# Causal attention of a four-layer kernel: steps ordered by query chunk, in blocks of two

## Chip, cores, metric

The kernel runs on the 8 cores of one Trainium2 chip. All cores compute the first two layers for the whole batch (4 sequences of 1024 tokens, 128 wide) and share the last two. The metric is the device time of the slowest core in microseconds (us).

## What is computed

The reference has four layers, each of the form x = x + layernorm(f(layernorm(x))). The change touches the first, causal attention with 16 heads of 64 and rotary embedding:

```python
q, k, v = (einsum('btd,od->bto', x, w) for w in (wq, wk, wv))   # 16 heads of 64
q, k = apply_rotary_emb(q), apply_rotary_emb(k)
scores = einsum('bhid,bhjd->bhij', q, k) * 64 ** -0.5
scores = where(tril(ones), scores, -inf)
probs = softmax(scores)
out = einsum('bhij,bhjd->bhid', probs, v)
out = einsum('bto,do->btd', out.reshape(b, t, 1024), wo)
```

A gated FFN, a second attention and a mixture of experts follow.

## The kernel before

It is written engine by engine: each engine has its own program with explicit semaphores, and each runs strictly in the order written. TensorE is PE in the profile, VectorE DVE, ScalarE ACT, GpSimd POOL, and SyncE's DMA queue SP.

The first attention works on 32 pairs g of heads (8 pairs for each of 4 sequences), one after the other. For one pair:

- **Projection** (`project`, L430). Four matmuls, queries and keys for two chunks of 512 tokens, each into one of the two PSUM banks of `ms`. VectorE's `turn` applies the rotary embedding: for each a multiplication (L1268, `extra<-ms`), which frees the bank, a shuffle (L1340) and an addition, in `TURN_ORDER`: both multiplications of the queries, both shuffles, both additions, then the same for the keys. Projection and turning of pair g + 2 happen during pair g.
- **High and low parts.** Each of q and k is split into a rounded high part (ScalarE, `high_part`, L882, eight of them, at the places in `HIGH_AFTER`) and the rest (`query_low_parts` on VectorE, `key_low_parts` on GpSimd, L1128).
- **Maxima** (`max_scores`, L452 and the mask L455). 19 uses of the two `ms` banks, alternating, give rough scores; VectorE reduces each (L1378) and frees the bank. `maxima` (L463) turns the result, ScalarE negates it (`minus_maxima`, L907), and two DMAs (`max_rows`) write it as a row of the operand of the scores. Pair g + 1's maxima are made during pair g. Uses 0 to 5 belong to the first head; use 6 is the first of the second head and waits for six of the eight high parts.
- **Scores** (`scores`, L478 to L483). Two matmuls, and a mask on the diagonal, for a tile of 128 keys against the queries that see it, in `st` (one half of `st` per head). ScalarE exponentiates (`exponentials`, L935) into one of the four slots of `p0`.
- **Weighing** (`weigh`, L503). Values times exponentials, summed in `av`; the two heads use the two halves of the array, 64 columns each. ScalarE copies `av` out (`drain_av`).
- **Sums.** GpSimd adds the exponentials (`add_keys`, L1140 to L1148) into `psum_keys`, TensorE sums over the partitions (`sum_keys`, L517), ScalarE copies (`drain_sums`), DMAs bring the sums into rows, VectorE inverts them (`invert_sums`), DMAs spread the inverse, and VectorE scales the output (`scale_out`).
- **Values** (`values`, L438) of pair g + 1: 16 small matmuls into both banks of `ms`, copied by ScalarE.

A pair has 8 steps, one for each key tile kt. Step kt of TensorE issues the scores of kt + 1 for head 0, then head 1 (all queries from kt * 128 to 1023, in one or two chunks), with maxima matmuls strewn in as `MAX_IN_STEP` says (all 19 in steps 1 to 3), then weighs kt. Values and the sums of pair g - 1 follow step 0, the turn of the maxima follows step 4, the projections steps 4 to 6, and a batch's output projection (`project_out`, L530, 64 matmuls) ends the pairs with g % 8 of 1 and 2. In the pair with g % 8 = 4 VectorE normalises the next sequence, in the one after TensorE transposes it.

`take(k)` hands out bank k of `ms` and waits until its former user has let it go:

```python
def take(k, by=None):
    if release[k]:
        pe.wait_ge(*release[k])
```

Of the kernel before, what the change touches and what calls it, by code (L numbers as in the profile page):

```python
# [25 lines left out]
P = 128  # L26
# [3 lines left out]
CH = 512  # L30
# [33 lines left out]
MAX_IN_STEP = {1: (0, 7), 2: (7, 13), 3: (13, 19)}  # L64
MAX_POINTS = 6
TURN_MAXIMA = 4
# [71 lines left out]
def key_chunks(kt):  # L138

    return [(max(c * CH, kt * P), (c + 1) * CH) for c in range(kt // 4, 2)]  # L140


def block_program(nc, x_in, early, masks, late, rope, wl0, wffn, wmoe, out):
    with ExitStack() as ctx:
# [51 lines left out]
        p0 = cut(4096, 4 * T).rearrange("p (k t) -> p k t", k=4)  # L196
# [53 lines left out]
        st = ctx.enter_context(nc.psum_tensor("st", [P, 2, T], F32))  # L250
        av = ctx.enter_context(nc.psum_tensor("av", [P, T], F32))
# [25 lines left out]
        st_full, exps, weighed, added = sem("st_full"), sem("exps"), sem("weighed"), sem("added")  # L277
# [39 lines left out]
        def _(sp):  # L317
# [38 lines left out]
            for g in range(-1, ALL):  # L356
                if g > 0:
                    sums_to_rows(g - 1)
# [6 lines left out]
                if g > 0:  # L365
                    spread_inverses(g - 1)
# [4 lines left out]
            sums_to_rows(ALL - 1)  # L371
            spread_inverses(ALL - 1)
# [17 lines left out]
        def _(pe):  # L390
# [74 lines left out]
            def scores(g, kt, h, chunk):  # L465


                u, s, chunks = g % 2, 2 * TILES * g + 2 * kt + h, key_chunks(kt)
                if chunk >= len(chunks):
                    return  # L470
                a, z = chunks[chunk]
                if kt == 0 and h == 0 and chunk == 0:
# [3 lines left out]
                if s >= 2 and chunk == 0:  # L476
                    pe.wait_ge(exps, s - 1)
                nc.tensor.matmul(st[:, h, a:z], ops0[:, u, KA, h, kt * P:(kt + 1) * P],  # L478
                                 ops0[:, u, QA, h, a:z], start=True, stop=False)
                mm = nc.tensor.matmul(st[:, h, a:z], ops0[:, u, KB, h, kt * P:(kt + 1) * P],  # L480
                                      ops0[:, u, QB, h, a:z], start=False, stop=True)
                if a == kt * P:
                    mm = nc.tensor.matmul(st[:, h, a:a + P], ident_r[:], mask_st[:], start=False, stop=True,  # L483
                                          skip_group_check=True)
                if chunk == len(chunks) - 1:
                    mm.then_inc(st_full, 1)

            def weigh(g, kt, chunk):

                chunks = key_chunks(kt)  # L490
                if chunk >= len(chunks):
                    return
                a, z = chunks[chunk]
                c = a // CH
                if chunk == 0:
                    pe.wait_ge(exps, 2 * TILES * g + 2 * kt + 2)
                    if kt == 0:
                        pe.wait_ge(values_ready, 2 * (g + 1))
# [3 lines left out]
                for h in range(2):  # L502
                    mm = nc.tensor.matmul(av[h * C0:(h + 1) * C0, a:z], v0[:, g % 2, kt, h * C0:(h + 1) * C0],  # L503
                                          p0[:, (2 * kt + h) % 4, a:z], start=(kt == 0), stop=last, skip_group_check=True)

                if last:
                    mm.then_inc(av_full, 1)
                elif chunk == len(chunks) - 1:
                    mm.then_inc(weighed, 1)

            def sum_keys(g):

                pe.wait_ge(added, 2 * (TILES - 1) * (g + 1))
# [7 lines left out]
            def project_out(b, half):  # L521

                if half == 0:
                    pe.wait_ge(scaled, PAIRS * (b + 1))
# [9 lines left out]

            def pair(g):
                coming, further = g + 1 < ALL, g + 2 < ALL
                for kt in range(TILES):

                    first, last = MAX_IN_STEP.get(kt, (0, 0)) if coming else (0, 0)
                    points = [first + (last - first) * n // MAX_POINTS for n in range(MAX_POINTS + 1)]  # L540
                    for h in range(2):
                        for part in range(2):
                            if kt + 1 < TILES:
                                scores(g, kt + 1, h, part)
                            elif coming:
                                scores(g + 1, 0, h, part)
                            for n in range(points[2 * h + part], points[2 * h + part + 1]):
                                max_scores(g + 1, n)
                    for part in range(2):
                        weigh(g, kt, part)  # L550
                    for n in range(points[4], points[6]):
                        max_scores(g + 1, n)
                    if kt == 0 and coming:
                        values(g + 1)
                    if kt == 0 and g > 0:
                        sum_keys(g - 1)
                    if kt == TURN_MAXIMA and coming:
                        maxima(g + 1)
# [1236 lines left out]
```

## Time and profile before

| | us |
|---|---|
| median of 3 runs | 1721.79 (1719.78 to 1722.06) |
| the profiled execution | 1722.55 |
| its span on the slowest core (core 2) | 1720.7 |
| spans of the eight cores | 1712.3 to 1720.7 |
| TensorE busy | 1508.2 |
| VectorE busy | 1171.0 |
| GpSimd busy | 902.8 |
| ScalarE busy | 867.2 |

A row of a timeline or a group gives the line of the kernel, the engine, and the tile written and read. Matmuls are pipelined, and their ends are modelled; how fast TensorE goes is read from start to start. `x4` in the timeline counts the passes of full-precision matmuls, of which one instruction has two.

### The profile page before, as it was taken

What the parts mean: (1) busy time and instruction counts of PE and PEld (TensorE: products, weight loads), DVE (VectorE), ACT (ScalarE), POOL (GpSimd) and SP (SyncE); (2) the same over time, 40 slices, a digit from 0 to 9 for tenths busy, and PEclk for the clock granted to TensorE, in tenths of its full rate; (3) what the DMA queues carried; (4) which work ended last, traced back from release to release, by engine and by line L of the source; (5) the groups of instructions that cost most, each with busy time, mean ns of one, the idle gap of its engine ahead of it and who ended that gap; (6) DMA issues with size and microseconds to landing.
All of it is one profiled execution on the core that took longest, in us unless ns stands there. A gap on an engine that the chain in (4) does not pass through costs nothing.

```text
span 1720.7 us, 23434 instructions; the slowest of 8 cores (1712.3 to 1720.7 us)
## 1 busy us (share of the span) xinstructions
PE 1508.2 (88%) x8488; PEld 938.2 (55%) x8488; DVE 1171.0 (68%) x2212; ACT 867.2 (50%) x1206; POOL 902.8 (52%) x691
## 2 busy tenths in 40 slices
PE   3899999999999999999999999999978857999386
PEld 2555555556655555566555556655546524555255
DVE  5777777776787777777867777776346786554432
ACT  2456665556556655555665555566411134666132
POOL 4465666665666676566666666656713253331000
PEclk8999999999999999999999999999969877999788
DMA  3000000010000000100000010000104000000000
GB/s 99 5 16 21 18 23 18 18 31 18 18 19 18 23 18 19 30 19 18 18 23 18 18 31 18 18 18 19 40 13 137 1 0 1 1 2 2 0 1 6
DMA packets 15347, 35.98 MB, mean 21 GB/s; under 512 B 3392, under 2 KB 9216, under 8 KB 14848
## 3 DMA queue, kind: packets, MB, share of 16 engines
q1 hardware_dynamic: 15232, 34.49, 7.1%
q8 instruction: 67, 1.10, 0.3%
q14 instruction: 48, 0.39, 0.1%
HBM read 33.40 MB, written 0.52 MB: 20 GB/s over the span
## 4 chain that ended last, share of the span: by engine, by line
PE 63%; DVE 14%; ACT 12%; issue 6%; POOL 3%; DMA 1%; ACTq 0%; POOLq 0%; DVEq 0%
PE av L503 12%; PE ms L452 10%; PE st L478 7%; PE ms L430 7%; ACT parts L882 6%; PE st L480 6%; PE ms L530 4%; ACT area L935 3%; DVE mx L1378 2%; DVE area L1293 2%; PE ms L716 2%; PE st L825 2%; PE st L483 2%; PE ms L455 2%; PE av L835 2%
## 5 line engine op out<-in xcount | busy, mean ns | idle before, releaser
L935 ACT ACTIVATE area<-st 128x512 f32<-128x512 f32 (+7 forms) x512 | 330.0, 648 | 414.0 <-PE st L483 248.9
L1378 DVE TENSOR_REDUCE mx<-ms 128x1 f32<-128x512 f32 (+3 forms) x596 | 377.6, 661 | 228.2 <-PE ms L452 180.5
L1148 POOL TENSOR_TENSOR area<-area 128x384 f32<-128x384 f32 (+5 forms) x384 | 448.8, 1194 | 91.8 <-ACT area L935 89.6
L478 PE MATMUL st<-parts 128*128 128x512 f32 (+3 forms) x768 | 325.6, 424 | 16.7 <-ACT area L935 16.6
L503 PE MATMUL av<-area 128*64 128x512 f32 (+3 forms) x1536 | 304.4, 503 | 0.7 <-ACT area L935 0.7
L1128 POOL TENSOR_TENSOR parts<-area,parts 64x1024 fp32r<-64x1024 f32 x64 | 159.3, 2488 | 252.5 <-ACT parts L882 240.2
L882 ACT ACTIVATE parts<-area 64x1024 fp32r<-64x1024 f32 x256 | 270.5, 1057 | 16.2 <-DVE area L1268 10.1
L452 PE MATMUL ms<-parts 128*128 128x512 f32 (+1 forms) x755 | 248.4, 383 | 31.8 <-DVE mx L1378 22.6
L480 PE MATMUL st<-parts 128*128 128x512 f32 (+3 forms) x768 | 265.4, 346 | 0.0
L1119 POOL TENSOR_TENSOR rstd<-var,neghalf 128x8 f32<-128x8 f32 (+3 forms) x34 | 48.8, 1436 | 351.1 <-DVE var L1285 351.0
L452 PEld LDWEIGHTS ms<-parts 128*128 128x128 f32 x755 | 127.8, 189 | 148.7 <-issue 61.8
L478 PEld LDWEIGHTS st<-parts 128*128 128x128 f32 x768 | 144.8, 189 | 101.3 <-issue 52.4
L1268 DVE TENSOR_TENSOR extra<-ms,area 128x1024 f32<-128x1024 f32 x128 | 150.4, 1213 | 43.1 <-PE ms L430 42.0
L480 PEld LDWEIGHTS st<-parts 128*128 128x128 f32 x768 | 145.8, 190 | 29.9 <-issue 21.8
L430 PE MATMUL ms<-xT,w 128*128 128x512 f32 x256 | 136.4, 638 | 4.7 <-DVE extra L1268 2.3
L1141 POOL TENSOR_TENSOR area<-area 128x896 f32<-128x896 f32 x64 | 134.6, 2103 | 0.1
L503 PEld LDWEIGHTS av<-area 128*64 128x64 f32 x1536 | 85.3, 135 | 85.4 <-issue 62.1
L483 PE MATMUL st<-mask_st,ident_r 128*128 128x128 f32 x512 | 120.5, 235 | 0.0
L1562 DVE TENSOR_REDUCE mx<-ms 128x1 f32<-128x512 f32 x128 | 85.3, 688 | 34.9 <-PE ms L716 34.7
L483 PEld LDWEIGHTS st<-mask_st,ident_r 128*128 128x128 f32 x512 | 96.6, 189 | 5.5
L1268 DVE TENSOR_TENSOR parts<-area,parts 64x1024 fp32r<-64x1024 f32 x64 | 92.5, 1446 | 2.8 <-ACT parts L882 0.7
L882 ACT ACTIVATE area<-ms 128x512 f32<-128x512 f32 (+1 forms) x100 | 56.7, 594 | 67.1 <-PE ms L517 27.1
(167 smaller groups left out, 1957.0 us busy)
## 6 DMA issues: line engine op xcount, KB each, us to landing
area<-inverse SPq DMA_DIRECT2D x64, 256.0 KB, 3.9
w<-wl SPq DMA_DIRECT2D x32, 192.0 KB, 2.4
area<-wmoe SPq DMA_DIRECT2D x8, 514.0 KB, 13.1
sum_rows<-area SPq DMA_DIRECT2D x128, 2.0 KB
area<-late SPq DMA_DIRECT2D x1, 1622.5 KB, 8.3
x_all<-x_in SPq DMA_DIRECT2D x1, 1536.0 KB, 14.4
area<-rope SPq DMA_DIRECT2D x1, 1024.0 KB, 9.3
parts<-mrows SPq DMA_DIRECT2D x64, 4.0 KB
```

What stands on the lines that cost most here:

```text
L430: nc.tensor.matmul(take(j % 2), w0[:, kind, :], xT[:, batch_of(g) % 2, c * CH:(c + 1) * CH], start=True, stop=True).then_inc(full_dve, 1)
L452: mm = nc.tensor.matmul(to[:, k, :], ops0[:, u, QA, h, i * P:(i + 1) * P], ops0[:, u, KA, h, c * CH:c * CH + width], start=True, stop=True)
L478: nc.tensor.matmul(st[:, h, a:z], ops0[:, u, KA, h, kt * P:(kt + 1) * P], ops0[:, u, QA, h, a:z], start=True, stop=False)
L480: mm = nc.tensor.matmul(st[:, h, a:z], ops0[:, u, KB, h, kt * P:(kt + 1) * P], ops0[:, u, QB, h, a:z], start=False, stop=True)
L483: mm = nc.tensor.matmul(st[:, h, a:a + P], ident_r[:], mask_st[:], start=False, stop=True, skip_group_check=True)
L503: mm = nc.tensor.matmul(av[h * C0:(h + 1) * C0, a:z], v0[:, g % 2, kt, h * C0:(h + 1) * C0], p0[:, (2 * kt + h) % 4, a:z], start=(kt == 0) ...
L882: return nc.scalar.activation(dst, src, ACT.Copy)
L935: nc.scalar.activation(p0[:, (2 * kt + h) % 4, kt * P:T], st[:, h, kt * P:T], ACT.Exp, scale=SCALE0).then_inc(exps, 1)
L1128: nc.gpsimd.tensor_tensor(ops0[rows, u, KB, h, :], ks[rows], ops0[rows, u, KA, h, :].bitcast(F32), ALU.subtract).then_inc(klo_done, 1)
L1148: done = nc.gpsimd.tensor_tensor(total[:, cols], total[:, cols], p0[:, (2 * kt + h) % 4, cols], ALU.add)
L1268: return nc.vector.tensor_tensor(dst, a, b, op)
L1378: nc.vector.tensor_reduce(to, scores, AX.X, ALU.max).then_inc(*free)
```

## The change

The order of the steps becomes `STEPS0`: first the four key tiles of query chunk 0, then the eight of query chunk 1, 12 steps. A step holds both heads, side by side in one half of `st`, and one exponential covers both. Steps come in blocks of two: block m issues the scores of steps 2m + 2 and 2m + 3, with maxima matmuls after each head's part (`MAX_AT`, from block 1 to block 4), and then weighs steps 2m and 2m + 1.

What else moves:

- `values(g + 1)` opens a pair, ahead of block 0. `sum_keys(g)` follows block 1 and sums what GpSimd has by then: chunk 1 of pair g - 1 and chunk 0 of pair g. A last call stands behind the 32 pairs.
- The turn of the maxima and the four projections stand behind block 4, around the weighing of the last two steps, followed by the scores of the next pair's first two steps.
- On ScalarE the values' copies follow step 1, the copies of `av` (chunk 0) and of the sums follow step 5, and the high parts follow steps 3, 4, 6, 7 and 8.
- On GpSimd there are 10 adds and one copy a pair instead of 14 and two; low parts follow steps 3 and 6.
- On VectorE `scale_out` comes behind the maxima, in two halves that belong to two pairs.

```diff
-MAX_IN_STEP = {1: (0, 7), 2: (7, 13), 3: (13, 19)}
+STEPS0 = [(0, kt) for kt in range(CH // P)] + [(1, kt) for kt in range(TILES)]
+N0 = len(STEPS0)
+P_SLOTS = 4
+ADDS = N0 - 2
+ADDS_FOR = [1, 1, 2, 3, 4, 4, 5, 6, 7, 8, 9, 10]
+MAX_AT = {1: (0, 0, 0, 0, 2), 2: (1, 1, 1, 2, 2), 3: (2, 1, 1, 2, 2), 4: (1, 1, 0, 0, 0)}
+HIGH_AFTER = {3: (0, 1), 4: (2, 3), 6: (4, 5), 7: (6,), 8: (7,)}
-PROJECT_IN_STEP = {4: (0, 2), 5: (2, 3), 6: (3, 4)}
-HIGH_AFTER = {1: (0, 1), 2: (2, 3), 3: (4, 5), 4: (6, 7)}
...
             def sum_keys(g):
 
-                pe.wait_ge(added, 2 * (TILES - 1) * (g + 1))
+                pe.wait_ge(added, ADDS * g + (3 if g < ALL else 0))
...
+            def block(g, m, maxima_used):
+
+                for k in range(4):
+                    scores(g, 2 * m + 2 + k // 2, k % 2)
+                    for _ in range(MAX_AT.get(m, (0,) * 5)[k] if g + 1 < ALL else 0):
+                        max_scores(g + 1, next(maxima_used))
+                for n in (2 * m, 2 * m + 1):
+                    weigh(g, n)
+
             def pair(g):
...
+                coming, further, use = g + 1 < ALL, g + 2 < ALL, iter(range(len(max_uses())))
+                if coming:
+                    values(g + 1)
+                for m in range(N0 // 2 - 1):
+                    block(g, m, use)
+                    if m == 1:
+                        sum_keys(g)
+                    for _ in range(MAX_AT.get(m, (0,) * 5)[4] if coming else 0):
+                        max_scores(g + 1, next(use))
+                if coming:
+                    maxima(g + 1)
+                if g % PAIRS == PAIRS - 3 and batch_of(g) + 1 < B:
+                    transposed_x(batch_of(g) + 1)
+                for j in range(CHUNKS if further else 0):
+                    project(g + 2, j)
+                for n in (N0 - 2, N0 - 1):
+                    weigh(g, n)
+                for j in range(CHUNKS, 2 * CHUNKS if further else 0):
+                    project(g + 2, j)
+                if coming:
+                    for n in range(2):
+                        for h in range(2):
+                            scores(g + 1, n, h)
                 if g > PAIRS and g % PAIRS in (1, 2):
                     project_out(batch_of(g) - 1, g % PAIRS - 1)
...
             def pair(g):
                 coming = g + 1 < ALL
...
+                for n in range(N0):
+                    exponentials(g, n)
+                    if n == 1 and coming:
+                        values(g + 1)
+                    if n == 5:
+                        drain_av(g, 0)
+                        drain_sums(g)
+                    if coming:
+                        for k in HIGH_AFTER.get(n, ()):
+                            high_part(g + 1, k)
+                if coming:
+                    minus_maxima(g + 1)
+                if g % PAIRS == PAIRS - 3 and batch_of(g) + 1 < B:
+                    drain_x(batch_of(g) + 1)
+                drain_av(g, 1)
```

The order in which the engines' instructions stand shows two places. The first is TensorE's from the last two projections of a pair on (L430 before, L439 after; L438 and L447 are the values). Before, behind the fourth projection:

```order
L430 MATMUL ms<-xT,w 128x512
L478 MATMUL st<-parts 128x512
L480 MATMUL st<-parts 128x512
L483 MATMUL st<-mask_st,ident_r 128x128
L478 MATMUL st<-parts 128x512
L480 MATMUL st<-parts 128x512
L478 MATMUL st<-parts 128x512
L480 MATMUL st<-parts 128x512
L483 MATMUL st<-mask_st,ident_r 128x128
L478 MATMUL st<-parts 128x512
L480 MATMUL st<-parts 128x512
```

A weighing, the scores of key tile 1 (10 rows) and another weighing follow before the values. After the change, from the third and fourth projections (`x2`) to the values:

```order
L439 MATMUL ms<-xT,w 128x512 x2
L484 MATMUL st<-parts 128x512
L485 MATMUL st<-parts 128x512
L488 MATMUL st<-mask_st,ident_r 128x128
L484 MATMUL st<-parts 128x512
L485 MATMUL st<-parts 128x512
L488 MATMUL st<-mask_st,ident_r 128x128
L484 MATMUL st<-parts 128x384
L485 MATMUL st<-parts 128x384
L488 MATMUL st<-mask_st,ident_r 128x128
L484 MATMUL st<-parts 128x384
L485 MATMUL st<-parts 128x384
```

One mask follows, and then the values (L447, 8 instructions), which take the banks that the third and fourth projections filled. The second place is ScalarE's between the first exponentials and the middle of the pair. Before (L882 `parts<-area` is a high part, `area<-ms` a copy of values or sums, `area<-av` of the output):

```order
L935 ACTIVATE area<-st 128x1024
L882 ACTIVATE area<-av 128x512
L935 ACTIVATE area<-st 128x1024
L882 ACTIVATE parts<-area 64x1024 x2
L935 ACTIVATE area<-st 128x896
L882 ACTIVATE parts<-area 64x1024 x2
L882 ACTIVATE area<-ms 128x512 x3
L935 ACTIVATE area<-st 128x896
L882 ACTIVATE parts<-area 64x1024 x2
L935 ACTIVATE area<-st 128x768
L882 ACTIVATE parts<-area 64x1024 x2
```

After, from the exponential of step 3 (the first row) on:

```order
L935 ACTIVATE area<-st 128x2x128
L886 ACTIVATE parts<-area 64x1024 x2
L935 ACTIVATE area<-st 128x1024
L886 ACTIVATE parts<-area 64x1024 x2
L935 ACTIVATE area<-st 128x1024
L886 ACTIVATE area<-av 128x512
L886 ACTIVATE area<-ms 128x512
L935 ACTIVATE area<-st 128x1024
L886 ACTIVATE parts<-area 64x1024 x2
L935 ACTIVATE area<-st 128x1024
L886 ACTIVATE parts<-area 64x1024
```

The fifth and sixth high parts, which the second head's maxima need, stand behind the exponentials of steps 4 to 6 and both copies.

## Rows read from the trace of the kernel before

**Rows 1.** The page: the span, and each engine's busy time.

```profile
span 1720.7 us, 23434 instructions; the slowest of 8 cores (1712.3 to 1720.7 us)
PE 1508.2 (88%) x8488; PEld 938.2 (55%) x8488; DVE 1171.0 (68%) x2212; ACT 867.2 (50%) x1206; POOL 902.8 (52%) x691
```

**Rows 2.** Windows: length, busy time of each engine, PEclk, DMA share, GB/s.

```profile
57.20:1248.20 1191.00, 1124.11 (x6091) 699.13 (x6089) 872.23 (x1414) 682.42 (x952) 771.22 (x580) 1.00 0.08 21
```

**Rows 3.** Line L463 in three windows: count, durations, first and last start.

```profile
L463 PE MATMUL ms<-cst,mx x31: 277/278/278, 86.4 to 1218.3; 128*16 128x128 f32 x31
...
L463 PE MATMUL ms<-cst,mx x3: 278/278/278, 415.5 to 499.9; 128*16 128x128 f32 x3
...
L463 PE MATMUL ms<-cst,mx x3: 278/278/278, 537.0 to 611.6; 128*16 128x128 f32 x3
```

**Rows 4.** TensorE's timeline over one interval: start, us, line, tile, idle before.

```profile
647.99 1.88 PE L430 MATMUL ms<-xT,w 128*128 128x512 f32 x4
...
655.73 0.39 PE L480 MATMUL st<-parts 128*128 128x512 f32 x1
655.96 0.22 PE L483 MATMUL st<-mask_st,ident_r 128*128 128x128 f32 x1
656.02 0.44 PE L478 MATMUL st<-parts 128*128 128x512 f32 x1
...
658.68 0.45 PE L478 MATMUL st<-parts 128*128 128x384 f32 x1 [0.49 <-ACT area L935]
...
659.80 1.94 PE L503 MATMUL av<-area 128*64 128x512 f32 x8
661.67 2.05 PE L438 MATMUL ms<-w,xT 128*128 128x128 f32 x16
664.65 1.07 PE L517 MATMUL ms<-area,ones 128*32 128x512 f32 x8 [0.93 <-ACT area L882]
...
671.74 0.47 PE L452 MATMUL ms<-parts 128*128 128x512 f32 x1 [0.64 <-DVE mx L1378]
...
684.25 0.59 PE L430 MATMUL ms<-xT,w 128*128 128x512 f32 x1
```

**Rows 5.** VectorE's timeline behind that last projection.

```profile
683.20 0.93 DVE L1387 RECIPROCAL inv_rows<-sum_rows 16x128 f32<-16x128 f32 x1
685.48 2.35 DVE L1268 TENSOR_TENSOR extra<-ms,area 128x1024 f32<-128x1024 f32 x2 [1.34 <-PE ms L430]
...
690.48 2.34 DVE L1268 TENSOR_TENSOR extra<-ms,area 128x1024 f32<-128x1024 f32 x2
```

**Rows 6.** Groups by form, 660 to 1060 us: busy, mean ns, idle before.

```profile
L882 ACT ACTIVATE parts<-area 64x1024 fp32r<-64x1024 f32 x87 | 91.9, 1056 | 2.1
L1378 DVE TENSOR_REDUCE mx<-ms 128x1 f32<-128x512 f32 x130 | 87.7, 690 | 64.0 <-PE ms L452 58.3 <-PE ms L455 3.0
...
L1141 POOL TENSOR_TENSOR area<-area 128x896 f32<-128x896 f32 x22 | 46.2, 2102 | 0.0
...
L935 ACT ACTIVATE area<-st 128x1024 f32<-128x1024 f32 x20 | 20.5, 1023 | 24.0 <-PE st L480 24.0
...
L882 ACT ACTIVATE area<-av 128x512 f32<-128x512 f32 x20 | 11.9, 597 | 8.0 <-PE av L503 8.0
```

**Rows 7.** An output projection on TensorE and what VectorE does behind it.

```profile
729.48 7.41 PE L530 MATMUL ms<-cst,area 128*128 128x128 f32 x64
...
736.93 0.89 DVE L1279 BATCH_NORM_STATS2 stats<-ms 128x6 f32<-128x128 f32 x4 [5.42 <-PE ms L530]
...
738.46 1.12 DVE L1401 TENSOR_SCALAR y<-ms,mv 128x128 f32<-128x128 f32 x4
```

**Rows 8.** TensorE's idle times of over 1 us, and a window's clock.

```profile
51.49 0.37 PE L463 MATMUL ms<-cst,mx 128*16 128x128 f32 x1 [2.67 <-DVE mx L1268]
...
1236.76 0.33 PE L478 MATMUL st<-parts 128*128 128x128 f32 x1 [1.16 <-ACT area L935]
...
50.30:57.10 6.80, 5.61 (x8) 2.13 (x9) 3.93 (x7) 0.27 (x1) 0.00 (x0) 0.50 0.01 1
```

More of the change, by code:

```diff
@@ L135, with step_cols @@
 MAX_HEADS = [next(n for n, (tiles, _) in enumerate(max_uses()) if tiles[0][0] == h) for h in range(2)]
-def key_chunks(kt):
-    return [(max(c * CH, kt * P), (c + 1) * CH) for c in range(kt // 4, 2)]
+def step_cols(n):
+    c, kt = STEPS0[n]
+    return max(c * CH, kt * P), (c + 1) * CH
 def block_program(nc, x_in, early, masks, late, rope, wl0, wffn, wmoe, out):
@@ L463, in maxima, with scores @@
                 nc.tensor.transpose(to[0:2 * TILES, 0:P], mx[:, 0, :], at["ident"]).then_inc(full_act, 1)
[L465 to L472, printed above, removed]
+            def scores(g, n, h):
+                u, s, kt, (a, z) = g % 2, N0 * g + n, STEPS0[n][1], step_cols(n)
+                if n == 0 and h == 0:
                     pe.wait_ge(hi_done, 8 * (g + 1))
@@ L533, in project_out @@
                 mm.then_inc(full_dve, 1)
-            def pair(g):
[L536 to L558, printed above, removed]
-                    if kt == TURN_MAXIMA and g % PAIRS == PAIRS - 3 and batch_of(g) + 1 < B:
-                        transposed_x(batch_of(g) + 1)
-                    if further:
-                        for j in range(*PROJECT_IN_STEP.get(kt, (0, 0))):
-                            project(g + 2, j)
@@ L579, in _ @@
             pe.wait_ge(ops_prepared, 1)
-            for h in range(2):
-                for part in range(2):
-                    scores(0, 0, h, part)
+            for n in range(2):
+                for h in range(2):
+                    scores(0, n, h)
             for g in range(ALL):
@@ L968, in _ @@
                 pair(g)
[L969 to L970 removed]
+            drain_sums(ALL)
             done = Tally(ms_act)
@@ L1113, in _ @@
         def _(pool):
-            own, var_done = Tally(pool_own), Tally(var_ready)
+            own, var_done, adds = Tally(pool_own), Tally(var_ready), Tally(added)
             low, high = slice(0, 64), slice(64, P)
@@ L1123, in key_low_parts @@
                 u, rows = g % 2, (low, high)[h]
-                if g > 0 and (g > 1 or h > 0):
-                    pool.wait_ge(added, 2 * (TILES - 1) * (g - 1) + 2 * h)
+                if adds.seen() > 0:
+                    pool.wait_ge(added, adds.seen())
                 pool.wait_ge(hi_done, 8 * g + 4 + 2 * h)
@@ L1170, in _ @@
             for g in range(ALL):
-                for kt in range(1, TILES):
-                    if kt == 1 and (g > PAIRS and g % PAIRS in (2, 3) or g % PAIRS == PAIRS - 4 and batch_of(g) + 1 < B):
+                for n, (_, kt) in enumerate(STEPS0):
+                    if kt > 0:
+                        add_keys(g, n)
+                    if n == 3 and (g > PAIRS and g % PAIRS in (2, 3) or g % PAIRS == PAIRS - 4 and batch_of(g) + 1 < B):
                         inverse_roots()
-                    if kt <= 2 and g + 1 < ALL:
-                        key_low_parts(g + 1, kt - 1)
-                    for h in range(2):
-                        add_keys(g, kt, h)
+                    if n in (3, 6) and g + 1 < ALL:
+                        key_low_parts(g + 1, n // 3 - 1)
             for _ in range(5):
```

149 lines of the change are left out of this document (63 added, 86 removed).

## The prediction

> **What bounds the kernel now.** I read the page first [rows 1]: TensorE is busy for 88% of a span of 1720.7 us, every other engine for 68% or less. The windows then show where [rows 2]: from 57 to 1248 us, the first attention, TensorE is busy 1124 of 1191 us at a granted clock of 1.00. The change touches this stage alone. It is 32 pairs of heads, and the one matmul that turns a pair's maxima marks them: 31 marks from 86.4 to 1218.3, so 30 intervals and 1131.9 us [rows 3]. An ordinary interval lasts 36.26 us, from the projection at 647.99 to the next one at 684.25 [rows 4]. Two that hold an output projection take 84.5 (415.5 to 499.9), the two around a new batch's tokens 74.6 (537.0 to 611.6) [rows 3].
>
> In one interval of TensorE's timeline the reader is to see its pace and its waits [rows 4]. The pace: a 512-column pass of scores 0.23 (655.73 to 655.96), a mask 0.06, a pass of a projection 0.43 (four in 1.88, less the tail), two 512-wide weighing steps 1.87 (659.80 to 661.67), of which 0.15 is the changeover, and the 16 values matmuls 1.8. The waits: 0.49 for an exponential, 0.93 before the sums, 0.64 for VectorE's maximum. These are idle by modelled ends; by start to start they are 0.66, 1.10 and 0.81, and some 0.3 more is scattered. So 2.9 of 36.26 is waiting and 33.4 is work.
>
> **What the change removes.** No column of any matmul is added or taken away. A pair has six groups of weighing instead of eight; a group costs some 0.1 to enter and 0.15 to 0.2 to leave, and with fewer waits on score steps, more on weighing steps, I take 0.8 less: 32.6 of work. Bounds are 0.3 (two changeovers at the 0.15 shown) and 1.2. The 1.10 before the sums goes, since values and sums stand two blocks apart. The 0.66 goes too: a step's exponential has another step's scores and two weighings to finish in. Four exponentials fewer save ScalarE little (1.02 for 1024 columns [rows 6]), and it isn't full. GpSimd's adds, by 2.1 for 896 columns [rows 6], come to some 18 a pair instead of 19.4, with 5 for the keys' low parts: 23 in more than 36, so I cost them at nothing. A slot of weights comes free when its sum is added, four steps on; that covers them up to a lag of two steps.
>
> **What it adds: a chain through three engines.** I start at P, the first projection of a pair, and follow who waits.
>
> Leg 1, P to the next pair's values. VectorE starts turning 1.23 after P (684.25 to 685.48) and ends its fourth multiplication at 690.48 + 2.34 = 692.82 [rows 4, 5]: 8.57 after P, 8.7 with the signal. It cannot be earlier, for the third multiplication waits on the additions of the first two. The values take both banks that the last two multiplications read. Before, they came 13.7 after P (647.99 to 661.67). Now TensorE has only two projections (1.72), two narrow weighings with changeover (1.06), two projections with a short wait (1.8) and two score steps (1.09 and 0.86) ahead of them: 6.5. So it **waits 2.2 in every pair**. VectorE itself is free at P: its last maximum ends before the two weighings ahead of it, and 1.25 of scaling and the reciprocal's 0.93 [rows 5] fit.
>
> Leg 2, values to the exponential of step 4: values 1.8, score steps of 256 and 128 columns 0.63 and 0.72, weighings of 512 and 384 with changeover 1.96, scores of step 4 0.97, the signal 0.2: 6.3.
>
> Leg 3 is on ScalarE. After that exponential stand two high parts, an exponential, the copies of `av` and of the sums, the exponential of step 6, and two more high parts. By their rows (1.02, 1.06, 0.60 [rows 6], less what successive ones overlap) that is 3 x 1.04 + 4 x 1.07 + 1.1 = 8.5. The seventh matmul of the maxima, the first of the second head, needs the last of these. TensorE reaches it about 13.4 after the values began, and the part is there 6.3 + 8.7 = 15.0 after: **a second wait, 1.6**. One of 0.5 lies before the first maxima, inside the same leg, so I don't add it.
>
> Leg 4, back to P: score steps 3.3, thirteen maxima 4.5, six weighings 5.2, three changeovers and the transpose 0.9: 13.9. The maxima still alternate over two banks, and VectorE needs 0.69 for each [rows 6] where TensorE comes again after 0.5 to 0.8: some five waits of 0.2 to 0.4, 1.2 in all. Together 15.1.
>
> The sum is 8.7 + 6.3 + 8.7 + 15.1 = **38.8 an interval**, 2.55 more than now. Check: 32.6 work + 2.2 + 0.5 + 1.6 + 1.2 = 38.1, so the two ways differ by 0.7, which I keep in the range.
>
> **The other intervals.** With an output projection (7.41 on TensorE [rows 7]) the values' first half follows it at once, but the second half needs bank 0, which VectorE gives back only after statistics and subtraction, 736.93 to 739.58 [rows 7]: 2.85 with the signal, less 0.9 of first half. The values end at 8.2 later than in an ordinary interval: 47.0, and 0.7 more in every second for its addition ahead of turning. Before it was 42.2; six times 5.1 is 31. In a batch's token interval eight subtractions of 128 columns (four such take 1.12 [rows 7]) stand ahead of turning: +2.2. In the next one the transposes and their copies put P off by 2.85. Together 82.7 against 74.6: three times 8 is 24. Eighteen ordinary ones: 46. Interval 0 grows by 4 and the last pair, whose maxima come late in the pair before, ends 7 sooner: −3. Sum +98.
>
> **The clock.** No row of the stage has a wait of 2.2. The nearest: after 1.16 idle at 1236.76 nothing falls; after 2.67 at 51.49 the granted clock is 0.50 from 50.3 to 57.1, 6.8 us [rows 8]. Bounds for one such wait are thus 0 and 3.4 us lost. 2.2 lies between, a little nearer to the second, and whether it falls will vary; I take a stretch half as long as that row's (1.7 lost) in every second pair: +26.
>
> The Trainium skill ("TensorE: Matmul & The Clock Gate", section "HAM oscillation — how this bites in real kernels") holds that a wait repeated in each iteration can bring the clock down each time, so that every iteration starts at the low level. By that rule the sum would have the loss in all pairs, which is the first rival.
>
> The profiled execution took 1722.55, 0.8 above the median of the three runs shown (1721.79). 1722.5 + 98 + 26 = 1846.5; against the median that is 1846.
>
> **The rivals.**
> - The clock falls in nearly every pair, once or twice. For it: there are two waits of 1.6 and more per pair, each followed by TensorE's own work. Against it: 1.16 passed unharmed. 31 x 1.7 to 3.4 is 53 to 105: 1873 to 1925.
> - Only one of the two long waits comes, for instance because ScalarE is ahead of my count. For it: my two sums differ by 0.7. Leg 3 then is 1.6 shorter, 50 us over the stage, and the clock falls less: 1770 to 1796.
> - Faster: VectorE gives the banks back in time. Place: the two banks of `ms`, at values and maxima. If TensorE meets them free (its stretch between P and values is slower than I count, and the maxima spread as planned), 2.2 and 1.2 go, 38.8 becomes 35.4, and 31 x 0.85 makes it 1696. It decides once the waits on banks sum to less than 0.85 a pair. For it: in the pair before, waits on VectorE come to only 0.8. Against it: 8.57 is measured, and 6.5 is made of measured passes.
> - No change: the gains (2.4) and the new waits cancel. They would have to be 2.5 smaller than counted.
>
> **Chances.** Forecast 0.52 (its own range 1815 to 1872), clock in all pairs 0.13, one wait only 0.24, no change 0.03, faster 0.08. The range 1778 to 1900 leaves out the last two, a third of the second and a sixth of the third: 0.2. Slower by over 0.2% (about what a measurement can tell from none) 0.89, within 0.03, faster 0.08.
>
> **What would show it.** Right: intervals of the maxima's turn of 38 to 41 us; waits of TensorE of about 2 us before the values (for VectorE's multiplication) and 1.5 before the seventh maxima matmul (for ScalarE's high part); no wait at the sums; slices with a clock under 1 inside the stage. Wrong: values that start less than 7.5 after P, a period under 36.5, or exponentials late for GpSimd's adds.

## The result, and the profile after

The changed kernel takes **1876.98 us** (median, 1876.46 to 1878.95) against 1721.79: a ratio of 1.0907 [1.0886, 1.0929] between the means. Here and below, medians and ratios leave out the executions in which the cores of one die, or of both, ran longer at a lower clock, which now and then happens whatever the version. The forecast of 1846 was right in sign, and the time lies inside the range, but 31 us above the forecast itself. The profiled execution took 1876.73 us, 154.2 more than the one before.

The page of the kernel after (the rows that answer to [rows 1]):

```profile
span 1874.9 us, 23016 instructions; the slowest of 8 cores (1858.8 to 1874.9 us)
...
PE 1544.9 (82%) x8496; PEld 977.6 (52%) x8496; DVE 1204.9 (64%) x2245; ACT 849.2 (45%) x1079; POOL 871.8 (46%) x532
```

No engine became the bound: all four hold a smaller share of the span than before. The time is waiting, all through the stage. The line that turns the maxima, now L472 [rows 3], and two windows on core 6 (length, busy time of each engine, PEclk, DMA share, GB/s):

```profile
L472 PE MATMUL ms<-cst,mx x31: 277/278/278, 92.8 to 1380.9; 128*16 128x128 f32 x31
```

```profile
89.90:1330.00 1240.10, 1073.62 (x5587) 681.05 (x5586) 837.93 (x1355) 609.61 (x757) 671.85 (x384) 0.96 0.07 18
1034.21:1073.98 39.77, 34.22 (x181) 21.03 (x181) 28.01 (x42) 21.01 (x26) 22.56 (x14) 1.00 0.07 19
```

The 30 intervals between marks take 1288.1 us; they took 1131.9. That is 156.2 more, so the rest of the kernel gives 2 back. The second window is one ordinary interval in which the clock did not fall: **39.77 us**, where the forecast had 38.8 and the kernel before 36.26.

TensorE's waits from 60 to 1370 us (time in all, times, the longest):

```profile
PE ms L461 <- ACT parts L886: 56.6, 62, 1.6
PE ms L461 <- ACT area L886: 47.3, 31, 1.5
PE ms L447 <- DVE extra L1267: 36.0, 23, 1.6
PE ms L439 <- DVE extra L1267: 12.8, 9, 2.0
PE ms L447 <- DVE y L1404: 11.4, 6, 2.2
```

L461 is a maxima matmul, L447 the values, L439 a projection. The first and third lines were forecast: the high parts (62 times, which are two a pair, 0.56 and up to 1.6), and VectorE's multiplications ahead of the values. The sums (L517) are gone from the list, as forecast. **The second line nobody forecast**: in each of 31 pairs a maxima matmul waits 1.5 for a copy that ScalarE makes.

TensorE in that interval (start, us, tile, idle before), from the first projection P to the next:

```profile
1034.21 1.88 PE L439 MATMUL ms<-xT,w 128*128 128x512 f32 x4
...
1042.75 2.05 PE L447 MATMUL ms<-w,xT 128*128 128x128 f32 x16 [1.59 <-DVE extra L1267]
...
1050.54 1.07 PE L517 MATMUL ms<-area,ones 128*32 128x512 f32 x8
1052.17 0.50 PE L461 MATMUL ms<-parts 128*128 128x512 f32 x1 [0.56 <-ACT parts L886]
1054.19 0.50 PE L461 MATMUL ms<-parts 128*128 128x512 f32 x1 [1.52 <-ACT area L886]
...
1059.23 0.50 PE L461 MATMUL ms<-parts 128*128 128x512 f32 x1 [1.60 <-ACT parts L886]
...
1073.98 1.45 PE L439 MATMUL ms<-xT,w 128*128 128x512 f32 x3
```

VectorE from just before P to the values, and ScalarE between the values and the seventh maxima matmul:

```profile
1033.08 1.81 DVE L1267 TENSOR_TENSOR area<-area 128x512 f32<-128x512 f32 x2
1034.82 0.93 DVE L1386 RECIPROCAL inv_rows<-sum_rows 16x128 f32<-16x128 f32 x1
1035.68 2.28 DVE L1267 TENSOR_TENSOR extra<-ms,area 128x1024 f32<-128x1024 f32 x2
...
1040.35 2.34 DVE L1267 TENSOR_TENSOR extra<-ms,area 128x1024 f32<-128x1024 f32 x2
```

```profile
1048.93 1.02 ACT L935 ACTIVATE area<-st 128x1024 f32<-128x1024 f32 x1 [0.23 <-PE st L485]
1049.98 2.13 ACT L886 ACTIVATE parts<-area 64x1024 fp32r<-64x1024 f32 x2
1052.14 1.02 ACT L935 ACTIVATE area<-st 128x1024 f32<-128x1024 f32 x1
1053.06 0.59 ACT L886 ACTIVATE area<-av 128x512 f32<-128x512 f32 x1
1053.54 0.60 ACT L886 ACTIVATE area<-ms 128x512 f32<-128x512 f32 x1
1055.99 1.03 ACT L935 ACTIVATE area<-st 128x1024 f32<-128x1024 f32 x1 [1.85 <-PE st L485]
1057.04 2.13 ACT L886 ACTIVATE parts<-area 64x1024 fp32r<-64x1024 f32 x2
```

Read them together. VectorE isn't free at P (1034.21): its scaling and the reciprocal run until 1035.75, and the turning starts 1.47 behind P, without idle time before it, instead of 1.23. The multiplications end at 1042.69, and the values start at 1042.75. The sums go into bank 1 of `ms` at 1050.54. The first maxima matmul uses bank 0, the second needs bank 1, which ScalarE must copy out first. That copy stands behind the exponential of step 5 and the copy of `av`, and ends at 1054.14; TensorE starts at 1054.19. Having stood still, TensorE brings the scores of step 6 late, so ScalarE idles 1.85 before 1055.99, and the fifth and sixth high parts end at 1059.17; the seventh maxima matmul starts at 1059.23. Each of the two engines waits once for the other.

The four legs of the prediction, from these rows:

| leg | forecast | measured |
|---|---|---|
| 1, P to values | 8.7 | 8.54 |
| 2, values to exponential of step 4 | 6.3 | 6.18 |
| 3, to the seventh maxima matmul | 8.7 | **10.30** |
| 4, back to P | 15.1 | 14.75 |
| sum | 38.8 | 39.77 |

**Output projections.** The values' second half waits for what VectorE does with bank 0 [rows 7]:

```profile
471.61 7.38 PE L530 MATMUL ms<-cst,area 128*128 128x128 f32 x64 [0.55 <-DVE extra L1267]
478.82 1.06 PE L447 MATMUL ms<-w,xT 128*128 128x128 f32 x8
481.73 1.16 PE L447 MATMUL ms<-w,xT 128*128 128x128 f32 x8 [1.84 <-DVE y L1404]
```

**The clock** fell inside the stage. Windows behind the values at 1123.28, in a pair with the same timeline:

```profile
1125.00:1135.40 10.40, 8.31 (x51) 4.84 (x51) 4.64 (x6) 8.91 (x12) 4.35 (x3) 1.00 0.00 0
1135.40:1138.80 3.40, 3.40 (x10) 2.83 (x9) 1.87 (x3) 1.42 (x2) 2.71 (x2) 0.50 0.11 14
```

For 3.4 us TensorE runs at 1.2 GHz instead of 2.4, just after its waits at 1132.70 (0.56) and 1134.73 (1.52). This interval, 1114.74 to 1155.34, takes 40.60 instead of 39.77. On all cores ordinary intervals without a fall take 39.6 to 39.8, and those with one of 3.4 us 40.2 to 41.2: one such fall costs 0.4 to 1.4, less where the slower stretch runs into the next wait. From the first turn of the maxima, at 52, to the last the cores have 16 to 29 such stretches each, 54 to 105 us in all (the kernel before has one, that of [rows 8]). Of all 179, 140 begin within 4 us behind the first maxima matmul of a pair, about where the two waits of 0.56 and 1.52 stand. This part of the kernel takes 1313.9 us on the core with the fewest and 1328.7 and 1328.3 on the two with the most; a straight line through the eight cores rises by 0.30 us for each us at the low clock and would have 1297 at none. By this estimate the clock costs some 16 to 32 us, and the waits the rest.

### The profile page after: what moved, and what is told of

It reads as the page before. It is cut to its first block and busy times, and to the rows that moved or that the text cites. A ratio compares the mean times of both kernels' runs of the same rounds, so it can differ in the third digit from the quotient of the medians.

```text
span 1874.9 us, 23016 instructions; the slowest of 8 cores (1858.8 to 1874.9 us)
## 1 busy us (share of the span) xinstructions
PE 1544.9 (82%) x8496; PEld 977.6 (52%) x8496; DVE 1204.9 (64%) x2245; ACT 849.2 (45%) x1079; POOL 871.8 (46%) x532
## 5 line engine op out<-in xcount | busy, mean ns | idle before, releaser
L1377 DVE TENSOR_REDUCE mx<-ms 128x1 f32<-128x512 f32 (+3 forms) x596 | 386.7, 662 | 323.6 <-PE ms L464 179.6
L1146 POOL TENSOR_TENSOR area<-area 128x1024 f32<-128x1024 f32 (+3 forms) x256 | 426.8, 1667 | 228.0 <-ACT area L935 203.9
L935 ACT ACTIVATE area<-st 128x1024 f32<-128x1024 f32 (+3 forms) x384 | 307.2, 809 | 450.6 <-PE st L488 352.6
L461 PE MATMUL ms<-parts 128*128 128x512 f32 (+1 forms) x755 | 279.1, 413 | 118.9 <-ACT parts L886 56.6
L503 PE MATMUL av<-area 128*64 128x512 f32 (+3 forms) x1536 | 292.9, 503 | 0.0
L461 PEld LDWEIGHTS ms<-parts 128*128 128x128 f32 x755 | 138.0, 200 | 259.9 <-ACT parts L886 98.3
L1123 POOL TENSOR_TENSOR parts<-area,parts 64x1024 fp32r<-64x1024 f32 x64 | 150.6, 2353 | 123.6 <-ACT parts L886 113.4
L484 PEld LDWEIGHTS st<-parts 128*128 128x128 f32 x768 | 155.3, 202 | 47.2 <-issue 31.6
L485 PEld LDWEIGHTS st<-parts 128*128 128x128 f32 x768 | 155.6, 203 | 21.8 <-issue 8.0
L439 PE MATMUL ms<-xT,w 128*128 128x512 f32 x256 | 137.4, 645 | 15.3 <-DVE extra L1267 12.8
L1138 POOL COPY area<-area 128x256 f32<-128x256 f32 x32 | 15.3, 478 | 280.4 <-ACT area L935 280.4
L447 PE MATMUL ms<-w,xT 128*128 128x128 f32 x512 | 69.1, 288 | 50.7 <-DVE extra L1267 39.2
```

Of the source, the lines that this page charges most:

```text
L439: nc.tensor.matmul(take(j % 2), w0[:, kind, :], xT[:, batch_of(g) % 2, c * CH:(c + 1) * CH], start=True, stop=True).then_inc(full_dve, 1)
L461: mm = nc.tensor.matmul(to[:, k, :], ops0[:, u, QA, h, i * P:(i + 1) * P], ops0[:, u, KA, h, c * CH:c * CH + width], start=True, stop=True)
L484: nc.tensor.matmul(to, ops0[:, u, KA, h, kt * P:(kt + 1) * P], ops0[:, u, QA, h, a:z], start=True, stop=False)
L485: mm = nc.tensor.matmul(to, ops0[:, u, KB, h, kt * P:(kt + 1) * P], ops0[:, u, QB, h, a:z], start=False, stop=True)
L935: nc.scalar.activation(p0[:, n % P_SLOTS, :, CH - (z - a):CH], st0[:, s % 2, :, CH - (z - a):CH], ACT.Exp, scale=SCALE0).then_inc(exps, 1)
L1123: nc.gpsimd.tensor_tensor(ops0[rows, u, KB, h, :], ks[rows], ops0[rows, u, KA, h, :].bitcast(F32), ALU.subtract).then_inc(klo_done, 1)
```

## The experiments

The theory after reading this trace: the time comes from three waits of TensorE in every pair, each on a bank of `ms` or a high part, and the one missed comes from the place of `drain_sums` on ScalarE. Rivals: the values' wait is the one that matters and brings the clock down; or the block order itself costs the time. The runs share a chip in groups, and each ratio is against the kernel before on that chip (medians there: 1721 to 1728).

### Values one block later

```diff
             def pair(g):
-                if coming:
-                    values(g + 1)
                 for m in range(N0 // 2 - 1):
                     block(g, m, use)
+                    if m == 0 and coming:
+                        values(g + 1)
...
-                    if n == 1 and coming:
-                        values(g + 1)
...
                         for k in HIGH_AFTER.get(n, ()):
                             high_part(g + 1, k)
+                        if n == 3:
+                            values(g + 1)
```

> The changed kernel with the values of the coming pair moved behind block 0 (ScalarE copies them behind the first two high parts). Theory (four causes in series, each about its own wait: 1.8 at the values, 1.8 at the second maxima matmul for the copy of the sums, 1.8 at the seventh for a high part, and the clock): the wait at the values goes, the chain over the copy of the sums starts 2 us earlier, an ordinary interval drops from about 40.5 to 38.5: about 60 us less, 1815 (1800 to 1830). Rival (the wait at the values only hides another that ScalarE's chain sets): the waits at the second and seventh maxima matmuls grow by as much, time within 15 us of 1877.

Measured: 1831.75, ratio 1.0631 [1.0601, 1.0661], so 45 less than the changed kernel. The values' wait is gone, and an interval without a fall takes 38.42: P to values 10.33, values to the seventh maxima matmul 13.33. The wait for the copy of the sums stays whole:

```profile
PE ms L461 <- ACT area L886: 47.4, 31, 1.5
```

The cores still have 19 to 25 low stretches. So the values' wait cost 1.35 a pair, and it isn't what brings the clock down: 163 of all 180 stretches begin, as before, within 4 us behind the first maxima matmul.

### The copy of the sums ahead of step 5

```diff
                     if n == 5:
                         drain_av(g, 0)
-                        drain_sums(g)
...
+                    if n == 4:
+                        drain_sums(g)
```

> The changed kernel with ScalarE's copy of the sums moved from behind the exponential of step 5 and the copy of av to behind the exponential of step 4 and its two high parts. Theory (the second maxima matmul waits 1.8 for this copy, and the exponential of step 6 and with it the seventh maxima matmul come later for it): its wait falls under 0.5, the seventh comes 1.5 earlier after the values, 45 us less: 1832 (1815 to 1845). Rival (ScalarE's own sequence of 8.5 us up to the sixth high part sets the seventh matmul whatever the second waits for): the wait only moves to the seventh, less than 15 us gained, 1862 to 1877.

Measured: 1820.38, ratio 1.0563 [1.0543, 1.0583], 57 less. TensorE on core 0, one interval, and its windows:

```profile
1036.94 2.05 PE L447 MATMUL ms<-w,xT 128*128 128x128 f32 x16 [1.57 <-DVE extra L1268]
1046.37 1.12 PE L461 MATMUL ms<-parts 128*128 128x512 f32 x2 [0.57 <-ACT parts L886]
1052.03 0.50 PE L461 MATMUL ms<-parts 128*128 128x512 f32 x1 [1.61 <-ACT parts L886]
```

```profile
89.90:1300.00 1210.10, 1071.82 (x5741) 674.88 (x5741) 860.20 (x1390) 625.77 (x778) 690.69 (x394) 0.99 0.07 19
```

The second maxima matmul now follows the first without a wait (x2), and the seventh comes 15.09 after the values instead of 16.48. The interval is 38.40: **this is the machine that the prediction described**, with its two waits, at 38.4 for its 38.8. The low stretches fall to 5 to 8 a core (20 to 34 us), none of them within 4 us behind the first maxima matmul, and the windows' clock is 0.99 instead of 0.96, though both other waits still stand. One line on ScalarE carries 1.4 a pair and most of the clock's part.

### ScalarE's order, further

```diff
-HIGH_AFTER = {3: (0, 1), 4: (2, 3), 6: (4, 5), 7: (6,), 8: (7,)}
+HIGH_AFTER = {3: (0, 1), 4: (2, 3), 5: (4, 5), 7: (6,), 8: (7,)}
...
-                    if n == 5:
+                    if n == 7:
                         drain_av(g, 0)
```

on top of the run before.

> As e2_sums_copied_early, and the fifth and sixth high parts behind the exponential of step 5 instead of 6, with the copy of av behind that of step 7. Theory: the seventh maxima matmul no longer waits (under 0.3), another 1.5 to 1.8 a pair: 90 us less than the changed kernel, 1785 (1765 to 1805); what is left is the wait at the values. Rival (VectorE's 0.69 for each maximum then paces the stretch, since the matmuls now come closer together): waits for VectorE grow by 1 a pair, 1800 to 1830.

Measured: 1794.51, ratio 1.0407 [1.0382, 1.0432]. The seventh maxima matmul's wait is gone (the high parts' line has only the 0.6 before the first), and most ordinary intervals take 37.7 (a few 36.8 to 37.2). The seventh matmul comes 13.67 after the values, 1.4 earlier, but half of this is given back at the projections (the values come 9.27 behind P instead of 8.55):

```profile
PE ms L447 <- DVE extra L1268: 31.2, 20, 1.6
PE ms L439 <- DVE extra L1268: 29.1, 25, 2.8
PE ms L461 <- ACT parts L886: 17.5, 31, 0.6
```

L439 was 12.9 in 9 times. VectorE, whose scaling of the output and reciprocal stand between the last maximum and the turning, is now late there in most pairs.

### The three edits together

```diff
+                    if m == 0 and coming:
+                        values(g + 1)
...
+HIGH_AFTER = {3: (0, 1), 4: (2, 3), 5: (4, 5), 7: (6,), 8: (7,)}
...
+                    if n == 7:
                         drain_av(g, 0)
...
+                        if n == 3:
+                            values(g + 1)
+                    if n == 4:
+                        drain_sums(g)
```

> The changed kernel with the values behind block 0, the copy of the sums behind the exponential of step 4 and its high parts, and the fifth and sixth high parts behind that of step 5. Theory (the three waits are in series, each removed by its own edit): no wait at the values, under 0.3 at the second and seventh maxima matmul; VectorE, late by 0.8 with the first three multiplications' banks as in e3_scalar_order, now shows: an ordinary interval of 36.2 to 36.6, time 1722 to 1745. Rival (GpSimd's adds, with the high parts come together, hold exponentials back): intervals of 37.5 and more, 1760 to 1785.

Measured: 1743.97, ratio 1.0091 [1.0069, 1.0112]. The seventh maxima matmul comes 10.51 after the values, and most ordinary intervals take 36.3, the 36.26 of before. The block order is thus no cost by itself: other places for the values, two copies and two high parts take all but 0.9% of the 9.1% away. What is left is VectorE's lateness at the projections (L439 28.1, 25 times).

### Scaling ahead of the low parts

```diff
+                if g > 0:
+                    scale_out(g - 1)
                 if g + 1 < ALL:
                     query_low_parts(g + 1)
                     maxima(g + 1)
-                if g > 0:
-                    scale_out(g - 1)
```

on top of the run before; it empties the place between VectorE's last maximum and the turning.

> As e4_three_together, and VectorE's scaling of the output ahead of the queries' low parts, where VectorE waits for ScalarE, instead of between the maxima and the turn. Theory (in e4 the turn starts late by what stands ahead of it on VectorE): the projections' waits for VectorE fall by 0.5 to 1 a pair, an ordinary interval of 35.5 to 36.0, 1700 to 1725, which is at or below the kernel before. Rival (what bounds e4 is TensorE's own work and the wait for the first high parts): within 8 us of e4.

Measured: 1723.90, ratio **0.9971 [0.9956, 0.9986]**: 0.3% faster than the kernel before, the only version here that is. An ordinary interval takes 35.40 against 36.24, and the projections wait 2.6 in all. That is a gain of some 12 us over 15 intervals, and the six with a batch's tokens gain 4 more. But the three that normalise the next sequence lose 11 together (40.0 to 41.3 against 37.0), and the six with an output projection 4, so that the time between marks is only 2 to 4 us shorter. In each of those three VectorE comes to the low parts late, and beside GpSimd (VectorE, then GpSimd, core 7):

```profile
210.17 1.30 DVE L1268 TENSOR_TENSOR area<-area 128x512 f32<-128x512 f32 x2
211.50 4.52 DVE L1268 TENSOR_TENSOR parts<-area,parts 64x1024 fp32r<-64x1024 f32 x2
```

```profile
212.34 2.60 POOL L1124 TENSOR_TENSOR parts<-area,parts 64x1024 fp32r<-64x1024 f32 x1
```

The two low parts take 4.52 instead of some 2.5 (the second, issued behind GpSimd's, 3.27 instead of 1.22). The clock falls in these three intervals too.

### Scaling in the middle of the maxima

```diff
                     nc.vector.tensor_reduce(to, scores, AX.X, ALU.max).then_inc(*free)
+                    if n == 6 and g > 1:
+                        scale_out(g - 2)
...
-                if g > 0:
-                    scale_out(g - 1)
...
+                elif g > 0:
+                    scale_out(g - 1)
```

on top of the run before. The scaling of a pair also comes one pair later.

> As e6_scale_first, but VectorE's scaling stands behind its seventh maximum of a pair, where it waits 1.67 for TensorE, instead of ahead of the queries' low parts. In e6 the ordinary interval is 35.40, but the three with the next sequence's moments are 40.3 to 41.0, since moments, scaling and a low part that runs beside GpSimd's (4.52 for two instead of 2.47) stand ahead of the first maximum. Theory: those three fall to 36 to 37, ordinary ones stay at 35.4: 10 to 14 us less than e6, 1708 to 1718, 0.5 to 0.9% faster than the kernel before. Rival (the scaling delays the eighth maximum and TensorE's bank by as much): ordinary intervals of 35.8 and more, 1720 to 1735.

Measured: 1851.26, ratio 1.0754 [1.0737, 1.0771]: almost 8% more than the run before, for moving two instructions that took 1.30 there. VectorE, GpSimd beside it, and TensorE behind it, on core 7:

```profile
189.48 5.50 DVE L1268 TENSOR_TENSOR area<-area 128x512 f32<-128x512 f32 x2
194.90 1.27 DVE L1378 TENSOR_REDUCE mx<-ms 128x1 f32<-128x512 f32 x2
```

```profile
189.30 2.37 POOL L1147 TENSOR_TENSOR area<-area 128x1024 f32<-128x1024 f32 x1
191.87 2.55 POOL L1124 TENSOR_TENSOR parts<-area,parts 64x1024 fp32r<-64x1024 f32 x1 [0.20 <-POOL area L1147]
```

```profile
195.63 0.69 PE L461 MATMUL ms<-parts 128*128 128x384 f32 x1 [3.74 <-DVE mx L1378]
```

Both theories fell. The scaling isn't a filler: beside GpSimd's work it takes 5.50, the banks come back late, and TensorE waits 3.74. All eight cores have 28 low stretches here (140 to 153 us), against 4 in the run before: with a wait of 3.7 in a pair the clock comes down in nearly every one.

### TensorE busy in the values' wait

```diff
-                    for n in range(2):
+                    for n, signal in ((0, True), (1, False), (1, False), (1, True)):
                         for h in range(2):
-                            scores(g + 1, n, h)
+                            scores(g + 1, n, h, signal)
```

The scores of step 1 are computed three times, to give TensorE something to do while it would wait.

> The changed kernel with the scores of the next pair's second step computed three times over, to the same place, just ahead of the values: 1.7 us more TensorE work in each pair, laid into the wait at the values. Theory (that wait costs what it lasts, and the clock, which falls once in most intervals, costs 15 to 30 us on top): intervals without a fall stay at 39.8, the stretches at half clock get fewer by a half or more, and the kernel gets faster by 8 to 25 us (1852 to 1869) though it does more. Rival (the falls come from the other waits, or cost nothing because they lie in waits): 1875 to 1890.

Measured: 1896.6 (1884.93 to 1906.79), ratio 1.0995 [1.0942, 1.1048], above what either expected. The wait before the values is gone from the ordinary pairs:

```profile
PE ms L461 <- ACT parts L886: 55.9, 61, 1.6
PE ms L461 <- ACT area L886: 45.8, 30, 1.5
...
PE ms L447 <- DVE extra L1267: 1.3, 1, 1.3
```

The cores still have 14 to 24 low stretches, 49 to 91 us (54 to 105 in the changed kernel). The theory that this wait brings the clock down fell here a second time. An ordinary interval stays at 39.84, since the work fills time that was waited away. The profiled execution grew by 8: the intervals with an output projection take more, 1.2 for the first of two and 0.9 for the second in the median of the cores, and the line through the cores has 1304 at none instead of 1297. The median grew by more (1.0995 against 1.0907). The profiled execution is the fastest of the four, and in the two longest the slowest core has a lower granted clock (1905.0 us at 0.921, 1901.0 at 0.935, against 1883.2 at 0.943), so part of the rest goes with the clock. How much isn't known.

### The kernel before, with the values first

```diff
                 coming, further = g + 1 < ALL, g + 2 < ALL
+                if coming:
+                    values(g + 1)
...
-                    if kt == 0 and coming:
-                        values(g + 1)
...
+                        if s == 1 and coming:
+                            values(g + 1)
...
-                        if s == 2 and coming:
-                            values(g + 1)
```

> The kernel before with one thing alone: the values of the coming pair stand at the head of a pair, ahead of step 0, and ScalarE copies them behind the second exponential. The projections stay in steps 4 to 6, so the banks are free 1 us ahead. Theory (values and sums back to back cost the kernel before 1.1 a pair, which the change took away): no wait at the values, none or under 0.3 at the sums, 0.8 to 1.1 less an interval, 25 to 35 us faster than before: 1690 (1683 to 1700). Rival (the time comes back at the exponential of the second head's first step or at the high parts, which now stand behind the values' copies): within 8 us of before.

Measured: 1773.94, ratio 1.0292 [1.0272, 1.0312]; the theory fell. It parts values and sums as the change does, and the wait at the sums went. But an ordinary interval takes 36.97 (671.45 to 708.42) instead of 36.26. The maxima matmuls now wait for high parts in 30 pairs, which they don't in the kernel before. That line, and TensorE, ScalarE and GpSimd in one interval, on core 3:

```profile
PE ms L452 <- ACT parts L882: 23.1, 30, 1.6
```

```profile
671.45 1.88 PE L430 MATMUL ms<-xT,w 128*128 128x512 f32 x4
...
697.50 0.33 PE L478 MATMUL st<-parts 128*128 128x128 f32 x1 [1.27 <-ACT area L935]
...
708.42 1.88 PE L430 MATMUL ms<-xT,w 128*128 128x512 f32 x4
```

```profile
693.64 0.81 ACT L935 ACTIVATE area<-st 128x768 f32<-128x768 f32 x1 [1.64 <-POOL area L1141]
694.48 2.14 ACT L882 ACTIVATE parts<-area 64x1024 fp32r<-64x1024 f32 x2
```

```profile
691.44 2.09 POOL L1141 TENSOR_TENSOR area<-area 128x896 f32<-128x896 f32 x1
```

An exponential waits 1.64 for the slot of `p0` that GpSimd's add gives back at 693.53, two high parts stand behind it, and the next exponential is late for TensorE, which waits 1.27. So behind the wait at the sums stands a second chain, over ScalarE and GpSimd. But the edit also makes this chain later: on ScalarE the values' copies now stand ahead of the first high parts, GpSimd's low part starts 17.13 after P instead of 16.06 (688.58 against 664.05), and its first long add ends 22.08 after P instead of 21.02. How much of the 0.71 the old wait had covered, and how much comes from the copies' new place, this run does not part. What it does show is that parting values and sums in this way brings no gain.

## Why the prediction was right and where it failed

- **Sign and place: right.** The stage alone grew, by waits of TensorE, with the two waits named: 1.59 before the values, for VectorE's multiplication, and 1.60 before the seventh maxima matmul, for a high part. By start to start the first is 1.81 less the mask's 0.06, so 1.75 against 2.2; taking it away gave 1.35 a pair.
- **Leg 1, 2 and 4: right** within 0.35, but legs 1 and 4 by luck in part. In leg 1 VectorE was to be free at P; it starts 0.24 later, since the scaling takes 1.81 and not 1.25, and the turning itself is shorter by 0.3 than in the row of before. TensorE's own work ahead of the values takes 6.8 for my 6.5. In leg 4 the five waits on banks that I priced at 1.2 hardly appear as waits (VectorE's maximum is named 17 times in all, at most 0.2), so the work there was counted too low.
- **Leg 3 failed: 8.7 forecast, 10.30 measured.** I added up ScalarE's instructions as if it never stood idle from the exponential of step 4 on, and had the second maxima matmul follow the first. I listed the copy of the sums in that chain, but did not ask who waits for it. The bank is shared: sums and the second maxima matmul both take bank 1. The run with the early copy shows the step by itself: leg 3 back to 8.9, interval 38.40.
- **The other intervals** came out above 47.0 and 47.7: 48.0 to 49.4 for the first of two and 50.6 to 53.1 for the second, with falls of the clock in all three of the second ones on core 6. The shortest first one is 8.2 above an ordinary interval, as forecast, and so carries the miss of leg 3. The step (the second half of the values behind VectorE's `y`) is the right one.
- **The gains that I counted.** The wait at the sums went, and exponentials are not late. But parting values and sums in the kernel before brought nothing, so that the 1.10 is a gain by itself isn't shown. 39.77 less the waits (1.75, 0.56, 1.52, 1.60) is 34.3 with the small waits in it; the 32.6 of work isn't tested by any single row.
- **The clock: the size was about right (26 forecast, 16 to 32 estimated from the cores), its origin wasn't.** I tied it to the 2.2 before the values. Without that wait the falls stay (19 to 25, and 14 to 24), without the one at the sums they are 5 to 8. The first rival, a fall in nearly every pair, is nearer than its 0.13 in count, 16 to 29 in 31 pairs, but each costs 0.4 to 1.4, not 1.7 to 3.4. The Trainium skill ("TensorE: Matmul & The Clock Gate", section "HAM oscillation — how this bites in real kernels") has a repeated wait bring the clock down in each iteration; the trace agrees for the wait of 3.7 (28 stretches on every core), and only in part for those of 1.5 to 1.8.
- **The sum.** Between the marks the forecast had 46 + 31 + 24 + 26 for the clock, 127; measured are 156. The 18 ordinary intervals grew by 78.6, the six with an output projection by 48.5, the six with tokens by 29.2, falls included. Of the 29 too much, 18 x 1.0 are leg 3 in the ordinary intervals (1.6 on leg 3 less 0.6 on the others), and the same step stands in the other twelve. The time falls where the first rival's was, but its mechanism alone would not have brought it there.
- **The rival with one long wait was wrong:** both came, and a third beside them.
- **The faster rival was wrong for this kernel.** Once the waits on banks and high parts are mostly gone, the ordinary interval is 35.40, but that this is the 35.4 that it gave is luck: its sum kept the 1.6 before the seventh maxima matmul, which is gone there. The total is then 1724 and not 1696, since the intervals that normalise and those with output projections give back most of what the others gain.

## What to carry to other kernels

When a producer is moved, list for every buffer that it shares who takes it next, and read where its release stands in the releasing engine's order: one copy, two instructions too late, cost 57 us here. A chain over several engines is longer than the sum of one engine's instructions as soon as another of them stands still inside it; walk it instruction by instruction, taking the later of both at each step. And a wait that is removed may only have covered the next chain: try the removal alone, with nothing else moved, before counting it as a gain.

## What the runs showed of the hardware

- **VectorE waits for GpSimd when both read SBUF.** A scaling of 512 columns takes 0.68 alone and 2.7 to 2.9 beside GpSimd's adds and low parts in the run with the scaling in the middle. The rows fit turns: GpSimd's add runs from 189.30 to 191.67, and the first scaling, issued at 189.48, ends at 192.23. GpSimd's low part runs from 191.87 to 194.42, and the second, issued at 192.15, ends at 194.97. Each ends some 0.55 behind the GpSimd instruction that had started ahead of it. The Trainium skill ("SBUF — State Buffer", section "Who interferes with whom") says that a VectorE instruction with both inputs in SBUF contends with a GpSimd instruction that reads SBUF, over a pair of ports held by one at a time. For adds and low parts the trace agrees. It does not for GpSimd's small instruction of 8 columns (`rstd`, 2.03): the second scaling of the pair at 210.17 lies, by the profile's times, wholly inside it and still takes 0.69. VectorE's maxima, which read PSUM, show nothing of it: 0.69 each, alone or beside any GpSimd instruction.
- **Short waits can bring the clock down, and which of them do isn't told by their length alone.** With 1.57 before the values, 0.57 at the first and 1.61 at the seventh maxima matmul a core has 5 to 8 stretches at 1.2 GHz. With 1.52 more at the second maxima matmul it has 16 to 29, and 140 of all 179 begin within 4 us behind the first maxima matmul, where without that wait none does. Without the first of these four waits it still has 19 to 25. What in the row of waits decides was not found.
